# The copy of the attention output bank: issued by ScalarE instead of VectorE

**Profile.** How to read it: one execution, slowest core, us unless ns; L and a number is a source line. 1 busy time by engine, 2 the same in 40 slices (tenths; PEclk the granted TensorE clock), 3 DMA queues, 4 the chain that set the end, 5 groups by cost and what they waited for, 6 DMA issues and landing times. The chain is left out here.

```text
span 909.3 us, 15109 instructions
## 1 busy us (share of the span) xinstructions
PE 821.9 (90%) x5083; PEld 545.4 (60%) x5083; DVE 576.6 (63%) x1010; ACT 459.3 (51%) x947; POOL 304.9 (34%) x291
## 2 busy tenths in 40 slices
PE   4899999999999999999998884589999999999995
PEld 3695433333333333333332662489999999999994
DVE  3875777898687888888880786445455344443442
ACT  1450066777667776777778465244333343333331
POOL 4653301000212102000742284365465353444432
PEclk9896779999999999999999996599999999999998
DMA  9011200323112030303212774253232222222211
GB/s 257 1 48 31 57 23 8 87 93 79 24 39 68 9 86 20 86 15 86 80 54 73 222 258 144 55 158 59 60 57 43 45 38 41 48 33 46 38 32 20
DMA packets 49235, 61.82 MB, mean 68 GB/s; under 512 B 16708, under 2 KB 43186, under 8 KB 48660
## 3 DMA queue, kind: packets, MB, share of 16 engines
q1 hardware_dynamic: 39688, 46.38, 18.3%
q0 software_dynamic: 8400, 12.12, 8.0%
q10 hardware_dynamic: 1076, 2.36, 1.1%
HBM read 32.73 MB, written 15.46 MB: 53 GB/s over the span
## 5 line engine op out<-in xcount | busy, mean ns | idle before, releaser
L1091 DVE TENSOR_REDUCE negmax<-m_ps 128x2 f32<-128x1024 f32 x256 | 305.8, 1220 | 53.4 <-PE m_ps L1178 53.0
L1070 ACT ACTIVATE probs<-s_ps 128x512 f32<-128x512 f32 x495 | 258.5, 604 | 112.1 <-PE s_ps L1215 112.1
L1215 PE MATMUL s_ps<-stack 56*128 56x512 f32 x495 | 161.8, 481 | 18.0 <-ACT probs L1070 16.8
L1215 PEld LDWEIGHTS s_ps<-stack 56*128 56x128 f32 x495 | 66.9, 188 | 174.6 <-ACT probs L1070 145.8
L1178 PE MATMUL m_ps<-stack 54*128 54x512 f32 x512 | 141.0, 457 | 3.7 <-DVE negmax L1091 1.9
L1229 PE MATMUL o_ps<-probs,v_aug 128*19 128x512 f32 x1024 | 138.4, 613 | 0.9 <-ACT probs L1070 0.9
L2078 PE MATMUL gate_bank<-weights,ht_hi 128*128 x630 | 127.1, 296 | 0.4 <-DVE ht_lo L1974 0.4
L2054 PE MATMUL h_ps<-weights,xt_hi 128*128 x525 | 115.3, 350 | 4.6 <-DVE xt_hi L1967 4.6
L1752 POOL DMA_INDIRECT out<-res,ido x35 | 57.0, 1628 | 140.2 <-DVE res L1996 140.2
L1800 ACT CAST ht_hi<-ht_ps 128x384 fp32r<-128x384 f32 x105 | 43.6, 488 | 119.3 <-PE ht_ps L2065 119.1
L2078 PEld LDWEIGHTS gate_bank<-weights,ht_hi 128*128 128x128 f32 x630 | 101.5, 189 | 0.6 <-issue 0.6
(11 more groups left out here) (217 smaller groups left out, 1072.6 us busy)
## 6 DMA issues: line engine op xcount, KB each, us to landing
stack<-parts SPq DMA_DIRECT2D x72, 144.0 KB
w_raw<-in_L_cond_w SPq DMA_DIRECT2D x9, 432.0 KB
w_raw<-in_L_cond_w SPq DMA_DIRECT2D x9, 384.0 KB
xn_scratch<-h SPq DMA_DIRECT2D x16, 192.0 KB, 2.1
x_in<-in_x SPq DMA_DIRECT2D x4, 576.0 KB, 8.9
o_scratch<-o_norm SPq DMA_DIRECT2D x16, 144.0 KB, 2.4
o_in<-o_scratch SPq DMA_DIRECT2D x16, 144.0 KB, 3.6
xr<-in_x SPq DMA_DIRECT2D x16, 144.0 KB, 3.8
```

What stands on the lines that cost most here:

```text
L1070: nc.scalar.activation(probs[:, st % 2, h], score_bank(k), ACT.Exp, scale=SCALE)\
L1091: nc.vector.tensor_reduce(negmax[:, half, first:first + count], m_ps[n % 2][:], AX.X, ALU.max, negate=True)\
L1215: nc.tensor.matmul(score_bank(k), stack[s][r, j, 1, kt // QT, (kt % QT) * P:(kt % QT + 1) * P], stack[s][r, j, 0, half], start=True, stop= ...
```

**Timings so far.**

- runs: 911.31, 902.56, 900.56 us
- the profiled execution: 911.31 us, its span 909.3 us
- mean granted TensorE clock: 0.944 of full speed
- TensorE matmul (PE) busy: 821.9 us, 90% of the span
- VectorE (DVE) busy: 576.6 us, 63%
- ScalarE (ACT) busy: 459.3 us, 51%
- steps of attention: about 114 to 501 us of the span
- 137 to 180 us, busy of 43.0 us: PE 40.64, DVE 36.02, ACT 29.96
- maxima matmuls L1178: 141.0 us busy; 3.7 us idle before them, 1.9 of it for VectorE's reductions
- scores matmuls L1215: 161.8 us busy; 18.0 us idle before them, 16.8 of it for exponentials

**Task.**

```python
B, N, C = x.shape                                  # 2, 1024, 288
h = _modulate(_ln(x), sh_msa, sc_msa)
qkv = (h @ w_qkv + b_qkv).reshape(B, N, 3, nh, hd).transpose(2, 0, 3, 1, 4)
q, k, v = (qkv[0], qkv[1], qkv[2])
attn = jax.nn.softmax(jnp.einsum('bhqd,bhkd->bhqk', q, k) * hd ** (-0.5), axis=-1)
o = jnp.einsum('bhqk,bhkd->bhqd', attn, v).transpose(0, 2, 1, 3).reshape(B, N, C)
...
x = x + g_msa[:, None, :] * o                      # after the projection of o
...
return x + g_mlp[:, None, :] * moe                 # after the mixture of experts
```

**Change tried.**

`out_of_bank` moves from VectorE's program to ScalarE's, with its waits and its semaphore. On ScalarE it stands behind the four exponentials of steps 0 (from the second group on) and 8 of each group, and once behind the last step. On VectorE it had stood behind the first item of the same steps; its loop over the items becomes plain. TensorE's program is not touched.

```diff
--- before.py
+++ after.py
@@ -1070,6 +1070,12 @@
                 nc.scalar.activation(probs[:, st % 2, h], score_bank(k), ACT.Exp, scale=SCALE)\
                   .then_inc(slot_free, 1)
 
+            def out_of_bank(turn):
+                act.wait_ge(pv_free, 2 + KT * (turn + 1))
+                if turn >= 1:
+                    act.wait_ge(max_mm, plan.out_at[turn - 1] + 1)
+                nc.scalar.copy(o_sb[:], o_ps[:]).then_inc(o_evac, 1)
+
             for n in range(SETUP_UNITS, SETUP_UNITS + LEAD_UNITS):
                 project(n)
             heads.load_stack(act, 1, (0, 1))
@@ -1077,8 +1083,13 @@
                 for st in range(STEPS):
                     for h in range(GH):
                         exponential(g, st, h)
+                    if st == 0 and g >= 1:
+                        out_of_bank(2 * g - 1)
+                    if st == KT:
+                        out_of_bank(2 * g)
                     if st in UNITS_IN.get(g, {}):
                         project(UNITS_IN[g][st])
+            out_of_bank(2 * GG - 1)
 
         @block.vector
         def _(dve):
@@ -1128,27 +1139,9 @@
                 else:
                     normalise(n, turn)
 
-            def out_of_bank(turn):
-                dve.wait_ge(pv_free, 2 + KT * (turn + 1))
-                if turn >= 1:
-                    dve.wait_ge(max_mm, plan.out_at[turn - 1] + 1)
-                nc.vector.tensor_copy(o_sb[:], o_ps[:]).then_inc(o_evac, 1)
-
-            for it in plan.lead:
-                item(*it)
-            for t, items in enumerate(plan.steps):
-                g, st = t // STEPS, t % STEPS
-                for it in items[:1]:
+            for items in (plan.lead, *plan.steps, plan.last):
+                for it in items:
                     item(*it)
-                if st == 0 and g >= 1:
-                    out_of_bank(2 * g - 1)
-                if st == KT:
-                    out_of_bank(2 * g)
-                for it in items[1:]:
-                    item(*it)
-            out_of_bank(2 * GG - 1)
-            for it in plan.last:
-                item(*it)
 
         @block.tensor
         def _(pe):
```

**Outcome.** The kernel now needs 0.54% more time.

| | before | after |
|---|---|---|
| median of 20 runs | 903.33 us (898.17 to 912.86) | 909.77 us (903.02 to 915.39) |
| ratio to before, 95% interval | | 1.0054 (1.0029 to 1.0080) |
| profiled execution, its span | 911.31 us, 909.3 us | 908.79 us, 907.0 us |
| busy: TensorE, VectorE, ScalarE | 821.9, 576.6, 459.3 us | 815.7, 568.0, 466.7 us |

The account below looks back on a forecast made before the run. It took attention to be bound by a loop between TensorE and ScalarE, not by busy time: 15 x 0.62 = 9.3, minus 0.5, about 9 us slower, so 911.5 us, range 904 to 919.

Parts of the forecast that it names:

- the price of a copy: Attention, ScalarE: a copy behind the step's fourth exponential adds 0.55 to 0.68 us to the loop, taken as 0.62.
- The step is a loop across two engines: Attention: exponentials, values and next scores pace each 2.83 us step; ScalarE idles 0.76 us in it; busy shares don't price the change.
- Taking the copy from VectorE returns almost nothing: Attention, VectorE: taking off 16 x 0.681 = 10.9 us of copies returns about 0.5 us.
- Fifteen copies that gate: Attention: fifteen of the sixteen moved copies gate values matmuls, 15 x 0.62 = 9.3 us slower.
- The last copy: End of attention: the sixteenth copy gates no values and trades 0.68 us for about 0.6.
- The rival: Attention, TensorE: each new gap slows values matmuls, 1.91 us instead of 1.05; 15 x 0.86 more, 924.5 us; slower, chance 0.09.

**Why the prediction was right, but for the price of a copy.**

- **What was forecast**: slower by about 9 us, 911.5 us, within 2%. Measured: 909.77 against 903.33 us, ratio 1.0054 (1.0029 to 1.0080), which is 4.9 us (2.6 to 7.2). That 911.5 lies within 2 us of 909.77 is in part luck: the medians differ by more than the ratio says (6.4 us), and the forecast cost of 9 us was well above the 5.7 us that the steps add up to below. The main cause is that ScalarE's copy of the output bank stands behind the fourth exponential of the step and the next values matmuls wait for it: each boundary step between two turns went from 2.83 to 3.23 us, 5.8 us in the fourteen that can be compared.
- **The step is a loop across two engines** (exponentials, values, scores, exponentials), so busy shares don't price the change. Right, but for the exponential that it goes through (see the price of a copy). An unread copy of the same shape on ScalarE, behind the same exponential but with nothing waiting for it, left the boundary step at 2.83 us; put in front of the moved copy it cost 0.51 us each. And with VectorE doing the copy one reduction later, ScalarE untouched, the step grew by 0.91 us.
- **Taking the copy from VectorE returns almost nothing.** Right: 0.5 us was allowed, and the steps between the boundaries show at most 0.2 us of it. VectorE's copy had been over 0.90 us before TensorE wanted the bank, and TensorE's idle time in front of the maxima matmuls is 3.7 us before and after. The Trainium skill's Perfetto Trace Analysis, "Identifying the Most-Contended Engine", advises to relieve the engine with the highest occupancy first, for VectorE and ScalarE by their busy share. VectorE was the fuller of the two, 63% against 51%, and relieving it of 10.9 us of copies (16 x 0.681) brought next to nothing in this trace. The same page's "Identifying Dependency Chains" points to the semaphores that an instruction waits for; here the wait for the copy's semaphore is what cost, in 14 places, 0.33 us of TensorE's idle time each.
- **0.62 us for each copy: this is the step that failed**, a term of the right sign that was sized too high; it measured 0.40. The prediction took the copy's place in the loop to be worth 0.55 to 0.68 us. Two things were left out. First, an engine's instructions lie closer than their recorded durations: the fourth exponential is recorded with 0.592 us, but the copy starts 0.48 us after it does (at 291.23 and 291.71), and so the copy, of 0.592 us too, ends only 0.48 us later than the exponential. The Trainium skill's Perfetto Trace Analysis, "Optimizing Scalar/DVE Operations", says that part of a recorded duration overlaps with the next instruction; this trace agrees, by 0.11 us. The prediction had a distance of 0.52 us in hand, as a quarter of the 2.07 us of four exponentials, and went up from there. Second, the values matmuls had not been waiting for the fourth exponential. Before, they start 0.32 us after TensorE's last maxima matmul starts (timeline of TensorE from 296.15 to 296.24 us):

```profile
295.91 0.39 PE L1178 MATMUL m_ps<-stack 54*128 54x512 f32 x1
296.23 0.61 PE L1229 MATMUL o_ps<-probs,v_aug 128*19 128x512 f32 x2
```

  and they keep this distance, 0.33 us, in a step with projections, where the last exponential had ended 1.54 us before them (at 271.77):

```profile
271.18 0.59 ACT L1070 ACTIVATE probs<-s_ps 128x512 f32<-128x512 f32 x1
...
272.98 0.40 PE L1178 MATMUL m_ps<-stack 54*128 54x512 f32 x2
273.31 1.05 PE L1229 MATMUL o_ps<-probs,v_aug 128*19 128x512 f32 x8
```

  Between the first boundary and the fifteenth the trace of before has 11 steps in which the fourth exponential ended over 1.4 us ahead of the values, with distances of 0.325 to 0.331 us, and 71 ordinary ones in which it ended about 0.22 us ahead, with distances of 0.316 to 0.329 us. Nor is 0.22 us a reaction time: the values at 479.19 start 0.05 us after the recorded end of their last exponential. So TensorE's own order held the values, and the loop runs through the third exponential, whose end frees the bank for the next scores; the maxima and the values follow those. This is read from the trace; no run tests it by itself.

  Behind a copy, ScalarE's or VectorE's, the values start 0.14 to 0.15 us after its recorded end. So 0.08 us (0.22 - 0.14) of the copy's delay fell into time that TensorE took anyway: 0.48 - 0.08 = 0.40.
- **Fifteen copies that gate, all at one price.** Fourteen cost 0.40 us each. At the fifteenth boundary values wait for the copy too, but there they had waited for VectorE's copy as well. Before, this place lay at half clock in the profiled execution, but the kernel with the unread copy, which leaves VectorE's copy where it was, shows it at full clock:

```profile
483.18 0.69 DVE L1145 COPY o_sb<-o_ps 128x512 f32<-128x512 f32 x1 [7.67 <-PE o_ps L1239]
...
484.02 1.05 PE L1239 MATMUL o_ps<-probs,v_aug 128*19 128x512 f32 x8 [0.23 <-DVE o_sb L1145]
```

  Either engine's copy starts 1.12 us after the old turn's last values matmuls start. That boundary step and the next took 1.96 and 2.31 us there, and 1.85 and 2.40 us with the copy moved, so the fifteenth copy cost nothing. The last copy gates no values; the transposes behind it began 1.96 us after the last values matmuls' start before (501.62 - 499.66) and 1.88 us after (499.43 - 497.55), 0.08 us gained. The sum is thus 5.8 - 0.1 = 5.7 us where the prediction had 9, and the ratio's interval, 2.6 to 7.2 us, holds it.
- **The rival, that each gap also slows TensorE by its clock, with 924.5 us.** It did not happen: from 250 to 460 us the granted clock is 1.00 with gaps of 0.33 us, and it is 1.00 with gaps of 0.84 us in the kernel with VectorE's late copy. The reading that it was built on was wrong too. Before, values matmuls took 1.91 us right behind an idle time of 1.63 us; in the kernel after the same place has the same idle time, and they take 1.05:

```profile
481.32 0.50 PE L1208 MATMUL m_ps<-stack 56*128 56x512 f32 x1 [1.63 <-DMA stack<-rows_lo]
...
481.82 1.05 PE L1222 MATMUL o_ps<-probs,v_aug 128*19 128x512 f32 x8
```

  So an idle time of 1.63 us does not by itself bring the half clock that the trace of before shows from 482.8 to 486.2 us (granted clock 0.51 there).

**What to carry to other kernels.**

Before moving work to a less busy engine, look at which instruction waits for its result, and at what stands in front of it in the new engine's order: here a free copy became a cost of 0.40 us each, and placed two exponentials earlier it cost 0.10. Price an added instruction by the distance between starts on that engine, not by its recorded duration, and take off what the waiting engine would have spent on its own order anyway; that a wait's semaphore came last does not show that it held the work up. And where the clock differs between two profiled executions, compare steps of the same kind and not spans: the spans here gave the wrong sign.

**What the runs showed of the hardware.**

- The 128x512 copy out of PSUM took 0.592 us on ScalarE and 0.681 us on VectorE, and from SBUF 0.621 us on ScalarE. The Trainium skill's VectorE: DVE Perf Modes gives, in "The TRN2 errata", cycle formulas from which an estimate is 0.570, 0.658 and 0.613 us; the trace has the same order, each 1 to 4% longer.
- Between exponentials the copy needed no table load: exponentials start 0.47 us after the copy does. The Trainium skill's ScalarE: Activation LUTs, "Table sets: the hidden batching unit", says that copy is part of every table set; the trace agrees.
- The values matmuls started 0.14 us after the recorded end of ScalarE's copy and 0.15 us after that of VectorE's.
- Idle time of TensorE of 0.84 us, once in a turn of about 24.5 us (391.9 / 16, in the kernel with VectorE's late copy), left the granted clock at 1.00. What set off the half-clock stretches in the lead-in, which moved the start of attention by 4.91 us between two executions, was not tried.
